# A rebuilt stretch ahead of a state-space scan, and reordered loads and sums, in a two-layer Perceiver kernel

## What was changed

It moves the load of `w1` behind the nine loads. The last convolution tile becomes four matmuls with diagonal matrices that GpSimd makes. Convolution, SiLU and softplus are done in halves, with one hand-written table load on ScalarE. The second block's keys are made and scaled ahead of the input projection. Two copies go from ScalarE to VectorE. A memset of 2048 elements shrinks to 16. The first two inputs are made by VectorE from B rows in PSUM. The first two blocks of values move into the loop, one per round, and `keys` runs one round further ahead at the end of a round. In rounds 0, 2, 4 and 6 TensorE takes the second sum too.

```diff
...
 LAST = UNITS - 1
+SUMS_PE = (0, 2, 4, 6)
 def on_vector(u, c):
...
         w2_at = at[0]
+        diag = dbx[:, 1, 0:2, :].rearrange("p t (k n) -> p (t k) n", k=2)
...
             key_rows(1)
-            sp.dma_start(w1[:, :], w1_d).then_inc(ld_w1, 16)
...
                   .then_inc(ld_kvg, 16)
+            sp.dma_start(w1[:, :], w1_d).then_inc(ld_w1, 16)
...
             def inputs(n):
-                if n >= 4:
+                if n >= 6:
...
             root(1, 1)
+            pool.wait_ge(conv_half, 1)
+            for n in range(DC):
+                pool.tensor_scalar(diag[:, n, :], ident, conv_w[:, ET - 1, n:n + 1], None, ALU.mult).then_inc(diag_made, 1)
...
             def input_of(i, s):
...
-                pool.wait_ge(ld_b[n % 4], 16 * (n // 4) + 16)
-                if i:
-                    pool.wait_ge(h_ready, 2 * i)
+                pool.wait_ge(ld_b[n % 4], 16 * ((n + 2) // 4))
+                pool.wait_ge(h_ready, 2 * i)
...
                                    hc[:, 1].rearrange("p t n -> p (t n)"), ALU.add).then_inc(hc_used[1], 1)
-            pool.wait_ge(delta_ready, 1)
+            pool.wait_ge(delta_ready, 2)
...
             pool.wait_ge(u_ready, 1)
-            input_of(0, 0)
-            input_of(0, 1)
...
                 input_of(i + 1, 1)
-                sum_of(i)
+                if i not in SUMS_PE:
+                    sum_of(i)
...
+            def inner(m):
...
+                act.activation(xpad[:, 2 * m:2 * m + 2, :, DC - 1:LP], bank(m, 0, 512)
+                               .rearrange("p (t b l) -> p t b l", t=2, b=B), ACT.Copy).then_inc(xz_sb, 1)
+                for t in range(2 * m, min(2 * m + 2, ET - 1)):
+                    ins = act.activation(acc[:, t, :], bank(m, (t % 2) * T, T), ACT.Identity, bias=conv_b[:, t:t + 1],
+                                         scale=conv_w[:, t, DC - 1:DC])
+                ins.then_inc(xz_sb, 1)
+            def gate(m):
+                act.wait_ge(xz, 3 + m)
+                act.activation(zT[:, m * 512:(m + 1) * 512], bank((6, 0)[m], 0, 512), ACT.Copy).then_inc(xz_sb, 1)
+            inner(0)
+            inner(1)
+            link(act.activation(aneg[:, :, :], a_log, ACT.Exp))
+            act.activation(aneg[:, :, :], aneg[:, :, :], ACT.Copy, scale=-1.0).then_inc(aneg_ready, 1)
+            gate(0)
+            acc_f = acc.rearrange("p t n -> p (t n)")
+            act.wait_ge(conv, 1)
+            act.activation(th[:, 0:512], acc_f[:, 0:512], ACT.Tanh).then_inc(tanh_made, 1)
+            act.wait_ge(pe_step, LAST_TAPS)
+            link(act.activation(acc[:, ET - 1, :], bank(5, 0, T), ACT.Identity, bias=conv_b[:, ET - 1:ET]))
...
+            act.activation(th[:, 512:1024], acc_f[:, 512:1024], ACT.Tanh).then_inc(tanh_made, 1)
+            gate(1)
...
+            act.preload_act_table_set("natural_log_exp_and_others")
+            for m in range(2):
+                act.wait_ge(pe_step, (DLIN0, DLIN1)[m])
+                if m == 0:
+                    act.wait_ge(xc_ready, 2)
+                for t in range(2 * m, 2 * m + 2):
+                    ins = act.activation(th[:, t * T:(t + 1) * T], bank(5 + m, (t % 2) * T, T), ACT.Abs, bias=b_dt[:, t:t + 1])
+                ins.then_inc(dlin_abs, 1)
+                act.wait_ge(dlin_abs, m + 1)
+                link(act.activation(th[:, m * 512:(m + 1) * 512], th[:, m * 512:(m + 1) * 512], ACT.Exp, scale=-1.0))
+            for m in range(2):
+                act.activation(th[:, m * 512:(m + 1) * 512], th[:, m * 512:(m + 1) * 512], ACT.Ln, bias=1.0).then_inc(sp_ln, 1)
...
+            act.wait_ge(delta_ready, 2)
             def decay(i, s):
...
             decay(0, 0)
+            for m in range(CH):
+                values_of(0, m)
             decay(0, 1)
-            for m in range(CH):
-                values_of(1, m)
...
                 decay(i + 1, 1)
+                for m in range(CH):
+                    values_of(i + 1, m)
                 if i + 2 < NC:
-                    for m in range(CH):
-                        values_of(i + 2, m)
...
             def attended(b):
-                if b:
+                if b == 0:
+                    dve.wait_ge(ld_w1, 16)
+                    taps = w1[:, conv_at:conv_at + ET * DC + ET]
+                    dve.tensor_scalar(taps, taps, 0.5, None, ALU.mult).then_inc(conv_half, 1)
+                else:
...
             normalise(1, attended, apart=True)
-            dve.wait_ge(ld_w1, 16)
-            taps = w1[:, conv_at:conv_at + ET * DC + ET]
-            dve.tensor_scalar(taps, taps, 0.5, None, ALU.mult).then_inc(conv_half, 1)
-            dve.wait_ge(conv_half, 1)
-            link(dve.memset(xpad[:, :, :, 0:DC - 1], 0.0))
-            dve.memset(dA[:, :, :, :], 0.0)
+            dve.memset(xpad[:, :, :, 0:DC - 1], 0.0).then_inc(conv_half, 1)
+            dve.memset(dA.rearrange("p s t (b l) -> p (s t b) l", b=B)[:, :, 0:1], 0.0)
+            key_maxima(1)
+            scaled_keys(1)
             def largest(i):
...
+                if m == 0:
+                    dve.wait_ge(conv_half, 2)
+                for n in range(DC - 1):
+                    for t in range(2 * m, min(2 * m + 2, ET - 1)):
...
+                        ins = dve.scalar_tensor_tensor(out=a, in0=xpad[:, t, :, n:n + L], scalar=conv_w[:, t, n:n + 1], in1=a,
...
+                    if n < DC - 2:
...
+            for m in range(2):
+                half_of = slice(m * 512, (m + 1) * 512)
+                dve.wait_ge(tanh_made, m + 1)
+                dve.scalar_tensor_tensor(out=xc[:, half_of], in0=th[:, half_of], scalar=1.0, in1=acc_f[:, half_of],
+                                         op0=ALU.add, op1=ALU.mult).then_inc(xc_ready, 1)
+            dve.wait_ge(xc_ready, 2)
...
+            dve.wait_ge(pe_step, DLAT)
+            dve.tensor_copy(dtT[:, :], bank(7, 0, T)).then_inc(dt_sb, 1)
+            dve.wait_ge(tanh_made, 3)
...
             ins.then_inc(acc_read, 1)
+            dve.wait_ge(pe_step, DBC)
+            dve.tensor_copy(bcT[0:S3, :], bank(4, T, T, 0, S3)).then_inc(dt_sb, 1)
...
+            for m in range(2):
+                half_of = slice(m * 512, (m + 1) * 512)
+                dve.wait_ge(sp_ln, m + 1)
+                dve.scalar_tensor_tensor(out=delta_f[:, half_of], in0=acc_f[:, half_of], scalar=0.0, in1=th[:, half_of],
+                                         op0=ALU.max, op1=ALU.add).then_inc(delta_ready, 1)
+            dve.wait_ge(delta_ready, 2)
...
             dve.wait_ge(z_gate, 1)
+            dve.wait_ge(u_ready, 1)
+            dve.wait_ge(pe_step, B_ROWS)
+            def first_input(s):
+                dve.tensor_tensor(dbx[:, s], u[:, :, :], bank(4, s * T, T).unsqueeze(1).broadcast_to([P, ET, T]), ALU.mult)\
+                   .then_inc(dbx_ready, 1)
             def scan(i, s):
...
                                   bank(5, s * T, T).unsqueeze(1).broadcast_to([P, ET, T]), ALU.mult).then_inc(hc_made, 1)
+            first_input(0)
+            scan(0, 0)
+            first_input(1)
             for i in range(NC):
-                scan(i, 0)
+                if i:
+                    scan(i, 0)
...
                     scaled_keys(i + 2)
-                if i + 1 < NC:
-                    largest(i + 1)
+                largest(i)
...
+            keys(1)
...
+            def into_inner(m, at):
+                for t in range(2):
+                    for c in range(CH):
+                        mm = pe.matmul(bank(at, t * T, T), w_in[:, c, (2 * m + t) * P:(2 * m + t + 1) * P], xnT[:, c, :],
+                                       start=(c == 0), stop=(c == CH - 1))
+                mm.then_inc(xz, 1)
+            into_inner(0, 0)
+            into_inner(1, 1)
+            into_inner(2, 6)
+            pe.wait_ge(diag_made, DC)
+            pe.wait_ge(conv_half, 2)
+            pe.wait_ge(xz_sb, 3)
+            for n in range(DC):
+                mm = pe.matmul(bank(5, 0, T), diag[:, n, :], xpad[:, ET - 1, :, n:n + L], start=(n == 0), stop=(n == DC - 1))
+            mm.then_inc(pe_step, 1)
+            into_inner(3, 0)
             for c in range(ET):
+                pe.wait_ge(xc_ready, c // 2 + 1)
...
             pe.wait_ge(dt_sb, 1)
+            pe.wait_ge(xz_sb, 5)
...
+                if t % 2:
+                    mm.then_inc(pe_step, 1)
...
+            pe.wait_ge(xz_sb, 6)
+            values_of(0, 0)
+            pe.wait_ge(dt_sb, 2)
+            for s in range(2):
+                mm = pe.matmul(bank(4, s * T, T), selector[0:2 * DS, s:s + 1].broadcast_to([2 * DS, P]), bcT[0:2 * DS, :],
+                               start=True, stop=True)
+            mm.then_inc(pe_step, 1)
+            values_of(0, 1)
...
             def read_rows(i):
...
                 sum_of(i, 0, hc[:, 0].rearrange("p t n -> p (t n)")).then_inc(hc_used[0], 1)
-            pe.wait_ge(acc_read, 1)
+            keys(2)
...
             for i in range(NC - 1):
+                if i == 0:
```

(83 more changed lines are left out.)

## The computation

```python
# state-space block: B, L = 2, 128; D_INNER 512, D_STATE 16, D_CONV 4, DT_RANK 128
xz = jnp.einsum('bld,ed->ble', x, W_in)
xp, z = jnp.split(xz, 2, axis=-1)
xpad = jnp.pad(xp, ((0, 0), (d_conv - 1, 0), (0, 0)))
xc = conv_b + sum((xpad[:, k:k + l, :] * conv_w[:, k] for k in range(d_conv)))
xc = jax.nn.silu(xc)
dbc = jnp.einsum('ble,fe->blf', xc, W_x)
dt, Bm, Cm = ...
delta = jax.nn.softplus(jnp.einsum('blr,er->ble', dt, W_dt) + b_dt)
dA = jnp.exp(delta[..., None] * -jnp.exp(A_log))
dBx = delta[..., None] * Bm[:, :, None, :] * xc[..., None]
# h = dA_t * h + dBx_t over the 128 positions, for each of 16 states
y = jnp.einsum('bles,bls->ble', hs, Cm) + xc * Dp
y = y * jax.nn.silu(z)
return jnp.einsum('ble,de->bld', y, W_out)
# layer 1 attention: kv = ctx @ Wkv + bkv; keys rounded to 8 bits by head and row, values by column over all keys
```

## The kernel as it stood

| what | us |
|---|---|
| median of 3 runs | 473.99 (473.25 to 474.28) |
| the profiled execution: its own time, its span | 474.57, 472.7 |
| busy PE, weight loads, DVE, ACT, POOL | 403.9, 306.2, 374.0, 309.0, 125.2 |
| of these, DVE in 110 to 200 us | 83.6 |
| first scan starts; second round's first scan starts | 111.31; 127.98 |

### Its profile

One profiled execution on the slowest core, in us unless ns is written; L12 is line 12 of the kernel. 1 busy time (PEld: TensorE's weight loads), 2 busy tenths in 40 slices (PEclk: granted clock), 3 DMA queues, 4 the chain that ended last, 5 costly groups with the idle time before them and its releaser, 6 DMA issues.

```text
span 472.7 us, 9274 instructions
## 1 busy us (share of the span) xinstructions
PE 403.9 (85%) x3774; PEld 306.2 (65%) x3814; DVE 374.0 (79%) x590; ACT 309.0 (65%) x394; POOL 125.2 (26%) x185
## 2 busy tenths in 40 slices
PE   8899699993888898489976988999989999988897
PEld 5788577762555555247744777777777777775586
DVE  3836623767699999988797999999999999964442
ACT  3247705658466656445387999999999999962110
POOL 4000300024666666610133533331111211100000
PEclk9999869996899989789998999999999999999999
DMA  8899501502011110017926444455555544000000
GB/s 282 293 440 368 78 0 24 223 3 66 22 24 22 24 20 4 0 65 291 411 89 268 179 180 179 179 203 202 229 207 211 205 180 180 1 1 1 0 2 22
DMA packets 13348, 63.58 MB, mean 134 GB/s; under 512 B 5978, under 2 KB 8954, under 8 KB 9850
## 3 DMA queue, kind: packets, MB, share of 16 engines
q1 hardware_dynamic: 12730, 59.45, 33.9%
q0 software_dynamic: 576, 3.54, 2.0%
HBM read 61.84 MB, written 1.15 MB: 133 GB/s over the span
## 4 chain that ended last, share of the span: by engine, by line
DVE 36%; PE 34%; issue 13%; ACT 7%; DMA 5%; SPq 2%; POOL 1%; DVEq 0%; ACTq 0%; POOLq 0%
DVE arena L1325 16%; DVE w L1325 8%; PE ps L1606 5%; DVE arena L1335 4%; PE ps L1967 3%; PE ps L1615 3%; PE ps L1565 2%; SPq L525 2%; PE ps L1501 2%; DMA arena<-in_segg 2%; PE ps L1705 2%; PE ps L1658 2%; DMA arena<-ks_scr 1%; PE ps L1978 1%; DVE arena L1221 1%
## 5 line engine op out<-in xcount | busy, mean ns | idle before, releaser
L1325 DVE CUSTOM_DVE_ANT_0 arena<-ps,arena 128x1024 f32<-128x1024 f32 x88 | 108.4, 1281 | 0.5 <-PE ps L1820 0.5
L1820 PE MATMUL ps<-arena 128*128 128x512 bf16 x216 | 68.1, 382 | 21.9 <-DVE arena L1325 18.7
L963 ACT ACTIVATE arena<-arena 128x4096 uint8<-128x4096 f32 x21 | 78.0, 3715 | 4.1 <-POOL arena L679 3.1
L1843 PEld LDWEIGHTS ps<-cst,arena 128*128 128x128 f32 x512 | 63.6, 141 | 24.8 <-issue 0.9
L1843 PE MATMUL ps<-cst,arena 128*128 128x128 f32 x512 | 77.6, 275 | 0.8 <-ACT arena L977 0.8
L1856 PE MATMUL ps<-vrow,arena 128*128 128x16 f16 x1024 | 59.7, 169 | 0.7 <-DVE arena L1335 0.6
L1856 PEld LDWEIGHTS ps<-vrow,arena 128*128 128x128 f16 x1024 | 53.2, 97 | 2.6 <-DVE arena L1335 1.3
L1325 DVE CUSTOM_DVE_ANT_0 w<-ps,arena 128x1024 f32<-128x1024 f32 x40 | 49.7, 1281 | 2.3 <-DMA arena<-ks_scr 2.3
L977 ACT ACTIVATE arena<-ps 128x512 f32<-128x512 f32 x91 | 47.5, 586 | 5.0 <-PE ps L1843 4.6
L1221 DVE TENSOR_TENSOR_SCAN arena<-arena 128x1024 f32<-128x1024 f32 x16 | 48.5, 3070 | 2.6 <-POOL arena L642 2.6
L1855 PE MATMUL ps<-vrow,arena 128*128 128x16 f16 x728 | 47.6, 170 | 0.2 <-ACT arena L977 0.2
(11 more groups left out here) (265 smaller groups left out, 718.0 us busy)
## 6 DMA issues: line engine op xcount, KB each, us to landing
arena<-ks_scr SPq DMA_DIRECT2D x16, 2048.0 KB, 8.1
arena<-in_w SPq DMA_DIRECT2D x1, 4488.0 KB, 16.4
arena<-in_columns SPq DMA_DIRECT2D x4, 1024.0 KB, 7.9
w<-in_w SPq DMA_DIRECT2D x1, 2927.0 KB, 12.9
arena<-in_w0b SPq DMA_DIRECT2D x1, 2560.0 KB, 16.6
arena<-in_w SPq DMA_DIRECT2D x1, 2048.0 KB, 7.8
arena<-bc_scr SPq DMA_DIRECT2D x16, 128.0 KB, 3.1
arena<-in_fill SPq DMA_DIRECT2D x1, 2048.0 KB, 7.7
```

The costliest lines, as they stand in the source:

```text
L963: act.activation(out8[:, :, 0], s_sb[u % 3], ACT.Exp, bias=nb[:, u % 3:u % 3 + 1], accum_out=zall[:, u:u + 1]).then_inc(p_ready, 1)
L1325: dve.tensor_tensor_reduce(s_sb[slot][:, keys], ps[:, 2 * (c % 2):2 * (c % 2) + 2, :].rearrange("p a n -> p (a n)"), ksb[h % 2][:, keys], ...
L1820: mm = pe.matmul(bank(2 * (c % 2) + m, 0, 512), qz[h // 8][:, h % 8, b * L:(b + 1) * L], kT[:, h // 8, k:k + 512], start=True, stop=True)
L1843: mm = pe.transpose(bank(4 + n % 3, k * P, P), words[:, w:w + P], ident)
```

## Expected

The change was taken to act in three places, each bound by something else, with VectorE full in rounds two to seven. Terms 4 + 8 + 1 = 13, and 474 less 13 gave 461.0 us, range 455.5 to 467.5.

## Measured

New time over old: 0.9694, so faster.

| | us |
|---|---|
| after, median of 4 runs | 459.41 (458.81 to 460.09) |
| before, median of 4 runs | 474.13 (473.25 to 474.30) |
| ratio, 95% interval | 0.9694 (0.9673 to 0.9714) |
| the profiled execution after: its own time, its span | 458.81, 456.7 |

The account below looks back on a forecast made before the run.

Parts of the forecast that it names:

- End of the first attention: End of layer 1's first attention: nine small loads issued ahead of w1 win 3.0 us, less idle before 16 matmuls 1: term 4.
- strongest way to the other side: w1 too late for keys and convolution, TensorE becomes the loop's bound, costing more than is won: 477 us; slower, chance 0.04.
- Up to the first scan: Stretch before the loop: TensorE's skip sums end last, at 105.3; first scan starts near 106.5 instead of 111.31, 4.8 us won.
- The first round: Loop's first round: VectorE's 3.92 us wait for late keys goes, less about 0.7 for added work; term 8.0 by second round.
- Rounds two to seven: Middle rounds of the loop: VectorE is full and keeps its work, so nothing changes.
- The last round: Loop's end: two scans win 2.4 us without the GpSimd sum, less 1.2 for maxima that now come last: term 1.

## Review

### Why the prediction was right, and where it missed

I predicted 461.0 us in a range of 455.5 to 467.5; 459.41 was measured. That the total came so close is luck in part: a missed gain of 4.3 us in the middle of the loop made up for a term of 4 us at the start of which at most about 1 is left, and two smaller errors cancelled.

**The main cause.** The change is faster by 14.7 us mainly because VectorE, the bound of the state-space loop, was freed of two kinds of delay. By the traces 11.2 us were won from the first scan to the last. One kind is GpSimd work that ran into its scans: where a scan of 2.26 us began beside a GpSimd add or product, it took 3.4 to 4.4 us. With only the four sums put back from TensorE on GpSimd, the loop took 6.3 us more, and the kernel 466.60 us in place of 459.41. With the first two inputs alone put back on GpSimd, the second scan ended 2.45 us later. The other kind is keys that came too late: with the old place of the keys alone, VectorE waited 3.8 us for them in the first round, and the kernel took 465.11 us. Next to these, the rebuilt stretch from the first keys to the first scan gave 3.6 us: 43.88 before, 40.24 or 40.25 in five of seven traces that have it. The other two had 41.58, and, with the first inputs put back too, 44.56, each with a drop of TensorE's granted clock to 0.5 near 65 us.

**End of the first attention, said: 4 us (3.0 for w1 behind the nine small loads, 1 for a less slow clock). Missed: the sum left out a wait.** The first keys start 2.9 us earlier in the trace after, but with the order alone put back the kernel took 459.90 us, and its keys started 0.8 us later than after. The products did start earlier (54.33, where 56.88 before), and the 16 matmuls behind them took 3.72 us at a granted clock of 1.00 for 6.34 at 0.58, more than the 1 us credited. What the sum left out, though my strongest way to the other side named it, is that the keys, next on TensorE, wait for `w1` and for six short GpSimd instructions after it. In the five traces with the new order the first of these started at 60.23 to 62.80 us, which left TensorE waiting 0.52 to 4.20 us ahead of the keys. The old order slows one wait, the new one opens another.

**Up to the first scan, said: 4.8 us, and that the skip sums on TensorE, not the inputs, end last ahead of it. Right in what ends last, large by 1.2.** VectorE's first input waits 1.97 us for the skip sums, and the stretch from first keys to first scan is 40.24 us for 43.88: 3.6 us. Which part of the rebuild gave them (the halves, the matmuls in place of the fourth convolution tile, the table load) no run separates. Only the first inputs were tried alone: with them back on GpSimd, the first scan ran beside the second input and took 4.32 us.

**The first round, said: the 3.92 us wait for keys goes, less 0.7 for added work, so 3.2; 8.0 with the stretch ahead of it. Right in the wait, small by 1.5.** The round won 4.73 us. The wait went, and so did some 2 us that the prediction did not count: the first scan was booked at 4.33 us beside the second GpSimd input, and takes 2.29 now that VectorE makes that input in 1.20. That 3.6 and 4.7 add up to 8.4, for 8.0 said, is luck: one term was 1.2 too large and the other 1.5 too small. Nor is the wait all order. The late keys came after an idle stretch of TensorE and ran mostly at a granted clock of 0.50 (112 to 120 us); they took 6.42 us before and 4.06 after, at 1.00.

**Rounds two to seven, said: "VectorE is full and keeps its work, so nothing changes". This step failed.** They won 4.34 us: 3.5 in three scans and 0.8 in a wait for keys. Full is not the same as at full speed. VectorE was busy for 83.8 of the 90 us from 110 to 200 us before, but in each of those six rounds the first scan was booked at 3.40 to 3.54 us, of which 1.14 to 1.28 were a wait inside the instruction. The second scan of the same round, at 2.26, stood in the same trace. With the change, every other one of the six no longer meets an add. A GpSimd add of no use, in the place of each of the four sums that had moved to TensorE, brought back 2.4 us in these rounds and 1.65 in the last, as much as the scans beside it grew, with nothing in the loop waiting for it. TensorE, which took the sums, kept VectorE waiting nowhere in these rounds. The keys ran a round further ahead, and that too was needed: with them in their old place VectorE waited 0.83, 0.63 and 0.62 us for them in the second, fourth and sixth rounds.

**The last round, said: 2.4 us for the scans, less 1.2 for the maxima that now come last. The first was right** (2.11, and 2.12 lost again with the sums put back), **the second missed.** The maxima did delay ScalarE's rounding: it started 4.02 us after the last scan instead of 2.76. But the next layer did not wait for it: end of scans to attention is 34.69 us, for 34.93.

**The strongest way to the other side, said: w1 too late, and TensorE the bound of the loop.** The first half is real in part, as above. The second shows, in part, only with the sums on TensorE and the keys in their old place, by the waits of 0.6 to 0.8 us above; even then the kernel took 465.11 us.

**Additivity.** With sums, keys and `w1` put back together the kernel took 471.55 us, 12.1 us more than after. Put back one by one they cost 7.2, 5.7 and 0.5, in sum 13.4. The difference is within the spread of the runs, but the traces show one conflict of that size. Putting the keys back cost the six full rounds 1.94 us with the sums on TensorE (66.49 for 64.55), and 0.2 with them on GpSimd (68.93 for 68.75).

What stays open is how much the order of `w1` is worth: nothing to about 1 us by the traces, while the runs alone do not exclude up to 3.6. Open too are up to 3 us by which the profiles differ in stretches that they share: TensorE's granted clock fell to 0.5 for some microseconds at other places in each execution.

### What to carry to other kernels

Before you call an engine full, compare the longest and the shortest time of the same instruction: a wait inside it is booked as work, and an operation of another engine may be its cause. Cut both traces at marks that they share: from first keys to first scan, five of seven traces agreed within 0.01 us while whole runs of one kernel moved by 2 and more; then look at the clock where one does not agree. When a load is moved behind others, follow its own reader too. And when a total comes out, check each term: here errors of 1.2 to 4.3 us in its terms nearly cancelled.

### What the runs showed of the hardware

A VectorE scan with both inputs in SBUF, the memory that holds the tiles, and a GpSimd add of two SBUF tiles did not share; one stood until the other was through. In the last round before, an add that takes 2.35 us elsewhere was booked at 4.33, from 198.35 to 202.68, because a scan held it up until 200.55, and the next scan was then booked at 4.36, ending 2.15 us after the add. The Trainium skill, in "SBUF — State Buffer", section "Who interferes with whom", says that only the port pair that VectorE and GpSimd share contends, as an exclusive lock for the whole instruction, and that a VectorE instruction with two SBUF inputs contends with a GpSimd one that reads SBUF. These traces agree: a scan takes 2.26 us alone, and one begun beside a GpSimd add or product ended 2.15 us after it in all 50 cases of eight traces. The same section of the Trainium skill says that a VectorE instruction with at most one SBUF input, outside its two-port modes, does not contend with GpSimd. These traces agree there too: the products with C, which read C from PSUM, take 1.2 us beside a GpSimd input of 2.36, as they do elsewhere:

```profile
177.89 2.32 DVE L1260 TENSOR_TENSOR arena<-arena,ps 128x1024 f32<-128x1024 f32 x2
178.12 4.68 POOL L646 TENSOR_TENSOR arena<-arena 128x1024 f32<-128x1024 f32 x2 [4.48 <-DVE arena L1251]
```

The first two inputs show the use of it: with their B rows in PSUM, VectorE made each in 1.20 to 1.22 us, where GpSimd took 2.36 and held up a scan.
